# First stage of a graph kernel: normalisation on ScalarE, mask on GpSimd, dense weights split inside the stage

**Profile.** The page is one execution under the profiler, slowest core; times in us unless marked ns, Lnnn a source line. Parts: engine busy times, 40 slices in busy tenths (PEclk is TensorE's granted clock), DMA queues, the critical chain, the costliest instruction groups (busy, mean ns, idle before and its releaser), DMA issues. The chain is left out here.

```text
span 7209.6 us, 111724 instructions
## 1 busy us (share of the span) xinstructions
PE 5375.1 (75%) x24484; PEld 4053.7 (56%) x24485; DVE 3331.9 (46%) x9222; ACT 2033.2 (28%) x3651; POOL 4158.0 (58%) x4227
## 2 busy tenths in 40 slices
PE   3645889999989999899997666666666665334999
PEld 1223777777777777777775333333443333234998
DVE  4992445455554554545553222222222222545765
ACT  1221334444344443444442000000000000223665
POOL 1115665656656566565642777777777775554554
PEclk7876999999999999999998888788878887556999
DMA  6223443334433344333332444444444443443221
GB/s 238 94 95 86 99 104 100 101 100 101 102 98 100 100 99 105 100 98 101 99 87 74 131 132 131 131 132 132 132 130 132 131 131 111 134 135 115 80 66 38
DMA packets 481468, 793.80 MB, mean 110 GB/s; under 512 B 82165, under 2 KB 356637, under 8 KB 481289
## 3 DMA queue, kind: packets, MB, share of 16 engines
q0 software_dynamic: 212096, 505.03, 27.1%
q1 hardware_dynamic: 243568, 261.56, 11.0%
q10 hardware_dynamic: 25625, 25.60, 1.1%
HBM read 594.17 MB, written 199.97 MB: 110 GB/s over the span
## 5 line engine op out<-in xcount | busy, mean ns | idle before, releaser
L568 POOL DMA_INDIRECT b_rows<-kept_rows,b_index x1664 | 1735.6, 1043 | 1222.8 <-PE b_sum_ps L638 768.0
L568 POOL DMA_INDIRECT c_rows<-rel_rows,c_index x1664 | 1579.8, 949 | 746.0 <-issue 422.7
L638 PE MATMUL c_sum_ps<-c_rows,c_sel 128*128 128x256 f32 x3328 | 1287.8, 519 | 768.9 <-DVE c_sel L689 491.6
L638 PEld LDWEIGHTS c_sum_ps<-c_rows,c_sel 128*128 128x128 f32 x3328 | 717.3, 245 | 1330.8 <-DVE c_sel L689 580.1
L638 PE MATMUL b_sum_ps<-b_rows,b_sel 128*128 128x257 f32 x3328 | 947.9, 431 | 343.4 <-DVE b_sel L685 182.5
L638 PEld LDWEIGHTS b_sum_ps<-b_rows,b_sel 128*128 128x128 f32 x3328 | 671.2, 211 | 583.9 <-DMA b_rows<-kept_rows,b_index 243.4
L1095 ACT ACTIVATE b_h_part<-b_h_ps,b_shift,b_g 128x500 fp32r<-128x500 f32 x800 | 613.9, 767 | 1113.2 <-PE b_h_ps L923 1113.2
L1239 DVE TENSOR_TENSOR b_h_part<-b_h_full,b_h_part 128x500 fp32r<-128x500 f32 x800 | 531.4, 678 | 437.7 <-ACT b_h_full L1095 437.2
L1414 ACT ACTIVATE c_win<-c_sum_ps 128x256 f32<-128x256 f32 x208 | 79.9, 384 | 2117.0 <-PE c_sum_ps L642 2117.0
L955 PE MATMUL b_y_ps<-first_of_Wo,b_h_part 128*128 128x256 f32 x3200 | 653.8, 297 | 21.5 <-DVE b_h_part L1239 17.7
L672 DVE COPY c_index<-src_of_edge x208 | 44.8, 216 | 1305.6 <-PE c_sum_ps L638 1259.1
(11 more groups left out here) (240 smaller groups left out, 8000.3 us busy)
## 6 DMA issues: line engine op xcount, KB each, us to landing
sum<-b_win POOLq DMA_DIRECT2D x208, 128.5 KB
b_rows<-kept_rows,b_index POOLq DMA_INDIRECT x1664, 2.9
c_rows<-rel_rows,c_index POOLq DMA_INDIRECT x1664, 2.8
c_so_far<-sum SPq DMA_DIRECT2D x208, 128.0 KB, 2.2
sum<-c_win SPq DMA_DIRECT2D x208, 128.0 KB
expert_rows<-a_zeros SPq DMA_DIRECT2D x1, 16640.0 KB
f_w<-in_L_ffn_w POOLq DMA_DIRECT2D x16, 1024.0 KB, 8.4
f_rows<-expert_rows SPq DMA_DIRECT2D x49, 260.0 KB, 2.7
```

The costliest lines, as they stand in the source:

```text
L568: nc.gpsimd.indirect_dma_start(out=rows[:, j, 0:D], out_offset=None, in_=table, in_offset=bass.IndirectOffsetOnAxis(ap=index[:, parity, j: ...
L638: nc.tensor.matmul(bank, sel[:, j, :], rows[:, j, :], start=j == 0, stop=j == CH - 1 and not onto).then_inc(rows_used, 1)
```

**Starting point.**

- time, median of three runs: 7195.44 us
- the profiled execution, its own time: 7211.06 us
- its span in the trace: 7209.6 us
- VectorE busy in 200 to 300 us: 99.29 us
- TensorE busy in 200 to 300 us, at a granted clock of 0.83: 63.33 us
- ScalarE, GpSimd busy in 200 to 300 us: 24.61, 19.24 us
- VectorE's last instruction of the first stage ends at: 524.32 us
- first instruction of the dense stage: 550.48 us
- DMA share in 200 to 300 us: 0.30

**Computes.**

```python
x = x + _L0_gnn_ref(_layernorm(x), W_self, W_neigh, src, dst)
...
h_self = feat @ W_self
h_neigh = feat @ W_neigh
h_sparse = _maxk(h_neigh, 32)        # the 32 largest of 256, others 0
summed = segment_sum(h_sparse[src], dst)
deg = segment_sum(ones, dst)
return h_self + summed / maximum(deg, 1)[:, None]
...
# first expert layer: 8 dense experts, W1, W2, Wo: (8, 256, 256)
h = relu(bn(einsum('bfd,edh->bfeh', x, W1) + b1))
h = relu(bn(einsum('bfeh,ehk->bfek', h, W2) + b2))
y = einsum('bfeh,ehd->bfed', h, Wo) + bo
```

**Modification.** ScalarE normalises, as x times 1/deviation plus `lower` (minus the mean over the deviation, a new small product on VectorE). GpSimd makes `kept` in two instructions, a mask (equal to the marker) and a product with h. In groups 1 to 24, one group for each of the 24 expert matrices, SyncE loads one matrix, ScalarE rounds it and GpSimd subtracts. The stage that split the weights is gone.

```diff
-            raw_life = ExitStack()
-
-            def raw_matrices(name):
-                return raw_life.enter_context(nc.sbuf_tensor(f"raw_{name}", [128, E0, KD, D], F32))
-
-
-            raw = {"W1": raw_matrices("W1")}
-            S["experts_in"] = {name: sem(f"{name}_in") for name in W}
...
-                first_linear(nc, A, M, T, S, P, own_sem, raw)
+                first_linear(nc, A, M, T, S, P, own_sem, W)
...
-            for name in ("W2", "Wo"):
-                raw[name] = raw_matrices(name)
-            split_weights(nc, A, S, sem, W, raw)
-            raw_life.close()
...
+        lower = sb("a_lower", [SUB, PER])
         xn = sb("a_xn", [SUB, PER, D])
+        raw = sb("a_raw", [128, KD, D])
+        mask = sb("a_mask", [SUB, D])
...
+        def replaced(g, j):
+            rounds = TOPK // 8
+            return g * (PER * rounds) + (j // 2 * 2 * rounds + 2 * (rounds - 1) + j % 2 + 1)
...
+        def piece_of(matrix, e):
+            return matrix[:, bass.ds(e, 1), :, :].rearrange("p a k d -> p (a k) d")
...
+                def load_and_store(m):
+                    with sp.Fori(1 + m * E0, 1 + (m + 1) * E0) as g:
                         for j in range(PER):
 
                             apart(sp, x_in[j], g * 16, S["started"])
                             apart(sp, x_free, g * PER + (j + 1), S["started"])
                             sp.dma_start(slot_of(x, g, j), tile_of(x_t, g * PER + j)).then_inc(x_in[j], 16)
+                        apart(sp, rest_done, g, S["started"])
+                        sp.dma_start(raw[:, :, :], A[f"L0_ffn_{names[m]}"][bass.ds(expert_of(g, m), 1), :, :].rearrange("e (k p) n -> p (e k) n", p=128)).then_inc(raw_in, 16)
...
-                load_and_store(1, 3)
-                load_matrices(sp, A, S, "W1", raw)
-                if G > 3:
-                    load_and_store(3, G)
+                sp.sem_inc(rest_done, 1)
+                for m in range(len(names)):
+                    load_and_store(m)
...
-                    act.wait_ge(kept_done, t + PER + 1)
+                    act.wait_ge(kept_done, t + 1)
                     act.dma_start(tile_of(kept_t, t), kept[:, j, :]).then_inc(kept_out[j], 16)
 
-                def group(g, first):
+                def group(g, m):
+                    first = isinstance(g, int)
                     act.wait_ge(mv_done, g * PER + PER)
                     nc.scalar.activation(dev[:, :], mv[:, :, 1], ACT.Sqrt, bias=eps[0:SUB, :]).then_inc(dev_done, 1)
+                    if not first:
+                        act.wait_ge(raw_in, g * 16)
+                        nc.scalar.activation(piece_of(W[names[m]][0], expert_of(g, m)), raw[:, :, :], ACT.Copy).then_inc(first_done, 1)
+                    act.wait_ge(tp_done, g * PER + PER)
+                    act.wait_ge(lower_done, g + 1)
+                    for j in range(PER):
+                        nc.scalar.activation(xn[:, j, :], slot_of(x, g, j), ACT.Identity, bias=lower[:, j:j + 1], scale=rstd[:, j:j + 1]).then_inc(xn_done, 1)
...
-                with pool.Fori(0, G) as g:
-                    for j in range(PER):
-                        pool.wait_ge(h_done, g * PER + j + 3)
-
-                        pool.wait_ge(xs_out[j], g * 16)
-                        nc.gpsimd.tensor_tensor(xs[:, j, :], slot_of(x, g, j), h[:, j, 0:D], ALU.add).then_inc(x_free, 1)
+                pool.sem_inc(mask_done, PER)
+                def keep(g, j):
+                    apart(pool, left_done, replaced(g, j), S["started"])
+                    apart(pool, kept_done, g * PER + j, S["started"])
+                    nc.gpsimd.tensor_scalar(mask[:, :], left[:, j, :], GONE, None, ALU.is_equal).then_inc(mask_done, 1)
+                    apart(pool, mask_done, g * PER + (j + 1 + PER), S["started"])
+                    apart(pool, kept_out[j], g * 16, S["started"])
+                    nc.gpsimd.tensor_tensor(kept[:, j, :], mask[:, :], h[:, j, D:2 * D], ALU.mult).then_inc(kept_done, 1)
+                def add_self(g, j):
+                    pool.wait_ge(h_done, g * PER + j + 3)
+                    pool.wait_ge(xs_out[j], g * 16)
+                    nc.gpsimd.tensor_tensor(xs[:, j, :], slot_of(x, g, j), h[:, j, 0:D], ALU.add).then_inc(x_free, 1)
+                for j in range(PER):
+                    add_self(0, j)
+                for m in range(len(names)):
+                    with pool.Fori(1 + m * E0, 1 + (m + 1) * E0) as g:
+                        for j in range(PER):
+                            keep(g - 1, j)
+                            if j == 1:
+                                apart(pool, first_done, g, S["started"])
+                                nc.gpsimd.tensor_tensor(piece_of(W[names[m]][1], expert_of(g, m)), raw[:, :, :], piece_of(W[names[m]][0], expert_of(g, m)), ALU.subtract).then_inc(rest_done, 1)
+                            add_self(g, j)
+                for j in range(PER):
+                    keep(G - 1, j)
+                pool.wait_ge(rest_done, G)
...
+                    dve.wait_ge(xn_done, g * PER)
                     nc.vector.reciprocal(rstd[:, :], dev[:, :]).then_inc(rstd_done, 1)
                     dve.wait_ge(rstd_done, g + 1)
-                    for j in range(PER):
-
-                        dve.wait_ge(tp_done, g * PER + (j + 1))
-                        nc.vector.tensor_scalar(xn[:, j, :], slot_of(x, g, j), mv[:, j, 0:1], rstd[:, j:j + 1], ALU.subtract, ALU.mult).then_inc(xn_done, 1)
+                    nc.vector.scalar_tensor_tensor(out=lower[:, :], in0=mv[:, :, 0], scalar=-1.0, in1=rstd[:, :], op0=ALU.mult, op1=ALU.mult).then_inc(lower_done, 1)
...
+                                if r == 0:
+                                    apart(dve, mask_done, g * PER + (j + 1), S["started"])
                                 nc.vector.match_replace(left[:, j, :], top[:, j, :], left[:, j, :] if r else h[:, j, D:2 * D], GONE).then_inc(left_done, 1)
-                        for i in range(2):
-                            j = 2 * pair + i
-                            dve.wait_ge(left_done, past + (2 * (TOPK // 8 - 1) + i + 1))
-
-                            dve.wait_ge(kept_out[j], g * 16)
-                            nc.vector.scalar_tensor_tensor(out=kept[:, j, :], in0=left[:, j, :], scalar=GONE, in1=h[:, j, D:2 * D],
-                                                           op0=ALU.is_equal, op1=ALU.mult).then_inc(kept_done, 1)
...
-def split_weights(nc, A, S, sem, W, raw):
-
-    first_done = sem("w_first_done")
-    rest_done = sem("w_rest_done")
-    with nc.Block() as block:
-
-        @block.sync
-        def _(sp):
-            for name in ("W2", "Wo"):
-                load_matrices(sp, A, S, name, raw)
-
-        @block.scalar
-        def _(act):
-            for name, whole in raw.items():
-                act.wait_ge(S["experts_in"][name], 16)
-                nc.scalar.activation(W[name][0][:, :, :, :], whole[:, :, :, :], ACT.Copy).then_inc(first_done, 1)
-
-        @block.vector
-        def _(dve):
-            for n, (name, whole) in enumerate(raw.items()):
-
-                dve.wait_ge(first_done, n + 1)
-                last = nc.vector.tensor_tensor(W[name][1][:, :, :, :], whole[:, :, :, :], W[name][0][:, :, :, :], ALU.subtract)
-            last.then_inc(rest_done, 1)
```

More of the change, by code:

```diff
@@ L218, in _, with first_linear @@
             sp.wait_ge(s, 16)
-def first_linear(nc, A, M, T, S, P, sem, raw):
+def first_linear(nc, A, M, T, S, P, sem, W):
     G, NB = P.groups, P.blocks
@@ L267, in first_linear @@
         rstd_done = sem("a_rstd_done")
+        lower_done = sem("a_lower_done")
         xn_done = sem("a_xn_done")
+        raw_in = sem("a_raw_in")
+        first_done = sem("a_w_first_done")
+        rest_done = sem("a_w_rest_done")
+        mask_done = sem("a_mask_done")
         tp_done = sem("a_tp_done")
@@ L286, in first_linear, with expert_of @@
         xs_t = M["xs"].rearrange("(t p) d -> t p d", p=SUB)
+        def replaced(g, j):
+            rounds = TOPK // 8
+            return g * (PER * rounds) + (j // 2 * 2 * rounds + 2 * (rounds - 1) + j % 2 + 1)
+        names = ("W1", "W2", "Wo")
+        assert G == 1 + len(names) * E0
+        def piece_of(matrix, e):
+            return matrix[:, bass.ds(e, 1), :, :].rearrange("p a k d -> p (a k) d")
+        def expert_of(g, m):
+            return nc.s_assert_within(g - (1 + m * E0), 0, E0 - 1, skip_runtime_bounds_check_because="the group is one of this matrix")
         with nc.Block() as block:
@@ L306, in store_xs @@
                     sp.dma_start(tile_of(xs_t, t), xs[:, j, :]).then_inc(xs_out[j], 16)
-                def load_and_store(first, end):
-                    with sp.Fori(first, end) as g:
+                def load_and_store(m):
+                    with sp.Fori(1 + m * E0, 1 + (m + 1) * E0) as g:
                         for j in range(PER):
@@ L358, in group @@
                         nc.scalar.activation(h[:, j, :], hp[j % 2][0:SUB, :], ACT.Copy).then_inc(h_done, 1)
```

(27 more changed lines are left out.)

**After the run.** New time over old: 1.0035, so close to no change.

The changed kernel takes 7212.64 us (median of 7 runs, 7208.43 to 7223.14) where the kernel before takes 7185.88 us (7 runs, 7175.55 to 7196.64) beside it: a ratio of 1.0035, with a 95% interval of 1.0024 to 1.0045. It is slower by 26.8 us; 5 us faster were forecast.

What follows compares the result with a forecast made beforehand. The prediction took a new chain through ScalarE and GpSimd to bound the first stage at 17.1 us a group. The sum 22 - 22.5 - 5, about -5 us, gave 7190 us, range 7160 to 7225 us.

Steps and rivals of the forecast that it cites:

- 22 us in the groups, less 5: First stage: 0.9 us more a group over 24 groups, less about 4 us (VectorE follows closer) and 1 us (W1 load).
- a chain through GpSimd: First stage: h of a slot waits for GpSimd's kept product, made after the tile before is added; 17.1 us a group.
- the length of one link: First stage, between h copies: add, mask, product, store issue and h, 2.9 us each; three make 8.8 us a group.
- head: First stage, from a group's last h copy through the next group's first h: 7.5 us, h's 0.6 us included.
- The weight subtraction: First stage, GpSimd: about 0.8 us a group, as far as h does not hide it.
- The saving behind the stage: Behind the first stage: the separate weight split falls away, saving 22.5 us.
- 4 us closer behind the last h copy: End of the first stage: VectorE follows the last h copy more closely, worth about 4 us.
- The load of W1 in one piece: First stage: this load no longer stands before the tile loads, worth about 1 us.
- the right way to a slower kernel: First stage: GpSimd needs 0.9 us for a mask and its waits; 18.3 us a group, kernel ends at 7219 us.
- The slower kernel: Whole kernel: slower by over 0.2%, chance 0.27, against 0.36 for within 0.2% and 0.37 for faster.
- Moving work off VectorE: First stage: takes 2.9 us a group from VectorE, adds about 0.2 us; alone it could do a group in 13.6 us.

**Why the prediction was wrong.**

The forecast was 7190 us (7160 to 7225), 5 us faster than the 7195 us then known; measured are 7212.64 us, 26.8 us slower than the 7185.88 us of the kernel before beside it, inside the range but on the other side. It lies inside by luck: by the forecast the first stage was to end 17 us later (22 us in the groups, less 5), and it ended 65.1 us later, a miss of 48 us, and some 15 us that nobody forecast came off behind it.

**The main cause of the slowdown is a chain through GpSimd.** ScalarE may copy h of a tile into its slot only when GpSimd has made the kept product of the group before from that slot, and GpSimd makes it only after adding x to the tile before. The forecast named this chain, and the trace shows it: 198.4 of the 309.6 us in which ScalarE stood idle before h copies end on GpSimd's kept product, none before the change. A group takes 19.28 us where it took 16.23 us, and the first stage ends 65.1 us later. With nothing altered but GpSimd's order, all four mask-and-product pairs ahead of the four additions, the mean of a group falls from 19.17 to 15.77 us and the kernel from 7212.6 to 7129.0 us, 58 us under the kernel before.

**The step that failed is the length of one link.** A link is what lies between the h copies of two tiles that follow each other; the head is what lies between the last h copy of a group and the first of the next. The forecast had 17.1 us a group, with three links of 2.9 us: 0.74 addition, about 0.5 mask, 0.74 product, about 0.35 store issue, 0.6 h copy. The first link of the group at 243 us measures 3.85 us: the h copy (0.60), 0.30 until the addition starts, 0.69 until the mask, 0.99 until the product (the mask itself takes 0.85), 0.72 for the product, and 0.55 until the next h copy. The mask had been guessed with no row of the same shape, and is about half of the miss. The other half lies in the hand-overs between engines: until the addition they are 0.18 to 0.30 us in the three links and had been priced at nothing; from the product's end to the h copy they are 0.53 to 0.64 us, with the issue of the store (0.27 us) inside it, and had been priced at 0.35. The three links are 11.4 us where 8.8 us were forecast, 2.6 us more. The head, from the end of the last h copy to the start of the first, was 7.3 us for 6.9 us.

**The weight subtraction costs nothing**, where 0.8 us a group was forecast: it runs beside the second h copy. With the split put back alone, groups still start 19.2 us apart. So 2.2 us more a group in the sum are 0.4 of head, 2.6 of links, and 0.8 less for the subtraction.

**The saving behind the stage was right.** 22.5 us were forecast for the vanished stage that split the weights; between the last instruction of the first stage and the dense stage, 26.16 us became 3.39 us, 22.8 us less. VectorE begins its table of edge blocks 4 us closer behind the last h copy, as forecast (6.1 for 10.3 us, from the start of that copy), but ends it only 2.7 us closer, as the table itself took longer. The load of W1 in one piece between tile loads had cost about 5 us once (two square roots 21.5 us apart for 16.2), not the 1 us of the forecast; with it back in the changed kernel, one gap of 23.3 us stands among those of 19.2.

**One term was missed, and its cause stays open.** Everything from the begin of the dense stage on takes some 15 us less. That is an estimate, the median less the begin in the trace: 7185.88 - 550.6 = 6635 us before and 7212.64 - 593.0 = 6620 us after. Four variants of the changed kernel give 6617 to 6630 us. The variant with the split stage put back has 6626 us, in the midst of them, so the absence of that stage does not explain the term. That variant took 7246.88 us, 34 us more than the changed kernel, of which the dense stage's later begin explains 27.7 us.

**The sum as measured:** the first stage ends 65.1 us later, the passage behind it is 22.8 us shorter, the rest about 15 us shorter: about 27 us, as the medians say.

**The forecast named the right way to a slower kernel**: a GpSimd that needs 0.9 us for a mask with its waits, a group of 18.3 us and a kernel of 7219 us. From the start of the mask to that of the product it took 0.99 us. That 7219 us lies close to the measured time is in part luck, as the group was 1 us longer still and the rest 15 us shorter. The slower kernel should have been the likeliest case: the mask had no row, and the trace before shows waits between engines, such as 0.17 us from the end of most h copies to GpSimd's addition, that the sum left out.

**Moving work off VectorE gained less a group than forecast.** VectorE was busy 99.29 us in 100 and is now busy 76.65; alone it was to do a group in 13.6 us. With the chain cut by GpSimd's other order, a group took 15.77 us for 16.2 before: 14.0 us of VectorE's work and 1.6 us of its waits for loads of x and for h copies. With the kept product back on VectorE and normalisation on ScalarE it took 16.28 us and the kernel 7154.07 us; nearly all of those 33 us come from the vanished split stage, the split load of W1 and the unexplained rest. With normalisation back on VectorE and the kept product on GpSimd, a group took 17.68 us and the kernel 7180.06 us.

**What to carry to other kernels.**

When work moves to an engine with time to spare, draw the new chain round the loop and put the instruction that frees a buffer ahead of those that nobody waits for: here this order alone is worth 84 us, 81 of them ahead of the dense stage. Price each link of such a chain by the distance between starts, hand-over included, and take a price for each operation from a row with its shape, or widen the range if there is none. A share of busy time (51 us in 100 on GpSimd here) says nothing about a chain that passes through the engine several times in a turn of the loop.

**What was not expected of the hardware.**

GpSimd's mask, one input and a compare with a constant, takes 846 ns for 125 x 256 values, longer than its product or addition of two inputs of that shape (726 and 724 ns). The Trainium skill, "GPSIMD Engine Reference", section 4.1 Engine selection, calls one-input operations roughly line-rate and two-input ones about half as fast as VectorE. The two-input part roughly agrees with this case: GpSimd's product takes 726 ns where VectorE's kept product, also of two inputs of that shape, took 421 ns. The one-input part does not hold for this operation, as 846 ns are twice the 408 ns of VectorE's one-input normalisation, and the measurement decides.

VectorE's product of 125 x 4 values takes 0.49 us in the changed kernel and 0.16 us where GpSimd stands still. It starts at 236.33 us, while GpSimd's addition runs (236.08 to 236.80 us), and ends at 236.82 us, with that addition. Its median in three kernels follows what GpSimd does beside it (changed; other order of GpSimd; kept product on VectorE, where GpSimd stands still beside it):

```profile
L494 DVE SCALAR_TENSOR_TENSOR a_lower<-a_mean_var,a_rstd x25: 163/494/496, 23.0 to 542.7; 125x4 f32<-125x4 f32 x25
```

```profile
L495 DVE SCALAR_TENSOR_TENSOR a_lower<-a_mean_var,a_rstd x25: 161/200/261, 23.3 to 465.5; 125x4 f32<-125x4 f32 x25
```

```profile
L491 DVE SCALAR_TENSOR_TENSOR a_lower<-a_mean_var,a_rstd x25: 161/162/164, 22.7 to 478.1; 125x4 f32<-125x4 f32 x25
```

(Lowest, median and highest ns.) In the second of these kernels it is the mask and not the addition that runs beside it, and it takes 0.20 us. The Trainium skill, "SBUF — State Buffer", section Terms, says that VectorE and GpSimd share a pair of ports which one holds for a full instruction while the other is blocked. Beside the addition this trace agrees, with 0.3 us (0.49 less 0.16) lost in each group on the chain; beside the mask of 0.85 us the product was not held to the mask's end.

TensorE's clock fell as well, though its matmuls are off the chain but for the first tile's. That tile's four matmuls take 3.78 us after 7 us of idle, at a granted clock of 0.50, the lower of its two levels (1.2 GHz); the second tile's take 1.88 us, and from 245.2 to 247.0 us the clock is 1.00. The first tile's matmuls were as slow before the change (3.78 us after 6 us of idle), so they are no cause of the slowdown. The mean granted clock of 200 to 300 us is 0.74 for 0.83 before. It followed the waits: with GpSimd's order altered it is 0.78.
